# Attention: the sums over keys in bursts of four key blocks, three buffers of probabilities, one mask row

### Which function is being tuned?

```python
xn = layer_norm(x, norm_w, norm_b)
q, k = (xn @ q_w + q_b), (xn @ k_w + k_b)          # split into 16 heads of 32
att = jnp.einsum('bnhl,bmhl->bnmh', q, k)
mask = src_mask.reshape(Bx, 1, Tx, 1)
att = att + (1.0 - mask) * -1000000.0
att = jax.nn.softmax(att, axis=2)
v = ((xn @ v_w + v_b) * src_mask[:, :, None]).reshape(Bx, Tx, H, -1)
y = jnp.einsum('bnmh,bmhl->bnhl', att, v).reshape(Bx, Tx, Dx)
```

### What was edited?

The weighing runs in every fourth unit, four key blocks in a row, instead of two key blocks in every second unit. The probabilities have three buffers, and the exponential of unit u waits for the turning of unit u-3 instead of u-2. The raw mask row has one buffer instead of two; its reload waits until GpSimd has made the mask terms from it.

```diff
@@ -633,8 +633,8 @@
         GROUPS = B * H // HG
         k, q = ring("k", 2 * HG, [P, T]), ring("q", 2 * HG, [P, T])
         v = ring("v", 2, [P, TT, HG, DH])
-        mrow, mneg = ring("mrow", 2, [P, T]), ring("mneg", 2, [P, T])
-        sm, nmax, pr = ring("sm", 2, [P, T]), ring("nmax", 2, [P, 1]), ring("pr", 2, [P, T])
+        mrow, mneg = sb("mrow", [P, T]), ring("mneg", 2, [P, T])
+        sm, nmax, pr = ring("sm", 2, [P, T]), ring("nmax", 2, [P, 1]), ring("pr", 3, [P, T])
         psums = sb("psums", [P, 4, HG, 2])
         pT = ring("pT", 2 * HG, [P, 2, T])
         rden = sb("rden", [P, HG, 2])
@@ -679,9 +679,9 @@
                              ).then_inc(v_in[c % 2].handle, 16)
 
             def load_mask(b):
-                if b >= 2:
-                    w(sp, "shifted", (b - 1) * PER_BATCH)
-                sp.dma_start(mrow[b % 2][:], io["mask0"][b:b + 1, :].broadcast_to([P, T])).then_inc(mask_in[b % 2].handle, 16)
+                if b >= 1:
+                    w(sp, "mneg_ready", b)
+                sp.dma_start(mrow[:], io["mask0"][b:b + 1, :].broadcast_to([P, T])).then_inc(mask_in[b % 2].handle, 16)
 
             def store_y(b):
                 w(sp, "y_ready", (b + 1) * PER_BATCH // PAIRS)
@@ -714,7 +714,7 @@
                 pool.wait_ge(mask_in[b % 2].handle, mask_in[b % 2].at(16 * (b // 2 + 1)))
                 if b >= 2:
                     w(pool, "shifted", (b - 1) * PER_BATCH)
-                nc.gpsimd.tensor_scalar(mneg[b % 2][:], mrow[b % 2][:], 1.0, 1.0e6, ALU.subtract, ALU.mult
+                nc.gpsimd.tensor_scalar(mneg[b % 2][:], mrow[:], 1.0, 1.0e6, ALU.subtract, ALU.mult
                                         ).then_inc(s["mneg_ready"].handle, 1)
 
         @block.tensor
@@ -738,7 +738,7 @@
                     if u >= 1:
                         w(pe, ("left_taken", "right_taken")[half], u)
                     for m in range(4 * half, 4 * half + 4):
-                        last = nc.tensor.transpose(TP[:, m * P:(m + 1) * P], pr[u % 2][:, m * P:(m + 1) * P], ident[:])
+                        last = nc.tensor.transpose(TP[:, m * P:(m + 1) * P], pr[u % 3][:, m * P:(m + 1) * P], ident[:])
                     last.then_inc(s["turned"].handle, 1)
 
             def weigh(g, m):
@@ -773,9 +773,9 @@
                     scores(u + 3)
                 if u < U:
                     turn(u)
-                if u >= PAIRS and u // PAIRS <= G and u % 2 == 1:
-                    weigh(u // PAIRS - 1, u % PAIRS - 1)
-                    weigh(u // PAIRS - 1, u % PAIRS)
+                if u >= PAIRS and u // PAIRS <= G and u % 4 == 3:
+                    for m in range(u % PAIRS - 3, u % PAIRS + 1):
+                        weigh(u // PAIRS - 1, m)
                 if u >= 2 * PAIRS and u % PAIRS == 1:
                     turn_back(u // PAIRS - 2)
 
@@ -841,12 +841,12 @@
 
             for u in range(U):
                 w(act, "shifted", u + 1)
-                if u >= 2:
-                    w(act, "turned", 2 * u - 2)
+                if u >= 3:
+                    w(act, "turned", 2 * u - 4)
                 if u % PAIRS == 0 and u >= 4 * PAIRS:
                     w(act, "y_ready", u // PAIRS - 3)
                 c, pair, j, second = place(u)
-                nc.scalar.activation(pr[u % 2][:], sm[u % 2][:], ACT.Exp, bias=nmax[u % 2][:, 0:1], scale=-1.0,
+                nc.scalar.activation(pr[u % 3][:], sm[u % 2][:], ACT.Exp, bias=nmax[u % 2][:, 0:1], scale=-1.0,
                                      accum_out=psums[:, u // PAIRS % 4, j, second:second + 1]).then_inc(s["exped"].handle, 1)
                 if u >= 1:
                     take_left(u - 1)
```

### What did one profiled run look like?

One profiled execution on the slowest core, in us unless ns is written; L12 is line 12 of the kernel. 1 busy time (PEld: TensorE's weight loads), 2 busy tenths in 40 slices (PEclk: granted clock), 3 DMA queues, 4 the chain that ended last, 5 costly groups with the idle time before them and its releaser, 6 DMA issues. The chain is left out here.

```text
span 6635.1 us, 86376 instructions
## 1 busy us (share of the span) xinstructions
PE 5586.8 (84%) x30592; PEld 3543.3 (53%) x30592; DVE 4664.3 (70%) x5664; ACT 4230.4 (64%) x6243; POOL 2482.7 (37%) x1098
## 2 busy tenths in 40 slices
PE   6999999997897578999578888887999578888884
PEld 2446666664443543444466666663444366666662
DVE  2329999995322544554799999994554599999993
ACT  1218888884111424554798998982555599999992
POOL 0000000000000000000599999991000299999995
PEclk9999999998998789999799999999999799999997
DMA  5344424323323343333555565552333555655554
GB/s 202 146 134 95 96 65 100 76 56 115 138 99 117 138 165 121 142 144 148 164 152 156 160 161 158 157 141 104 142 143 130 163 160 155 158 152 154 154 151 171
DMA packets 598091, 909.84 MB, mean 137 GB/s; under 512 B 104473, under 2 KB 243865, under 8 KB 597157
## 3 DMA queue, kind: packets, MB, share of 16 engines
q1 hardware_dynamic: 586212, 879.10, 44.4%
q0 software_dynamic: 5120, 16.78, 0.7%
q10 hardware_dynamic: 6336, 8.52, 0.4%
HBM read 577.82 MB, written 326.39 MB: 136 GB/s over the span
## 5 line engine op out<-in xcount | busy, mean ns | idle before, releaser
L1624 POOL TENSOR_TENSOR scan_hC<-scan_h,scan_Crep 128x1024 f32<-128x1024 f32 x1024 | 2395.0, 2371 | 2619.5 <-DVE scan_h L1857 2594.7
L1788 ACT ACTIVATE scan_a<-scan_dt,scan_A 128x512 f32<-128x512 f32 x2048 | 1368.9, 697 | 94.0 <-DVE scan_h L1857 76.7
L1658 PE MATMUL scan_y<-ident,scan_hC 128*128 128x128 f32 x8192 | 1112.0, 279 | 294.8 <-POOL scan_hC L1624 289.9
L1658 PEld LDWEIGHTS scan_y<-ident,scan_hC 128*128 128x128 f32 x8192 | 902.2, 141 | 682.4 <-POOL scan_hC L1624 634.5
L1857 DVE TENSOR_TENSOR_SCAN scan_h<-scan_a,scan_carry,scan_h 128x512 f32<-128x512 f32 x1024 | 1216.8, 1260 | 17.9 <-ACT scan_a L1788 14.9
L1857 DVE TENSOR_TENSOR_SCAN scan_h<-scan_a,scan_h 128x512 f32<-128x512 f32 x1024 | 1155.5, 1200 | 59.2 <-ACT scan_a L1788 58.5
L1764 ACT COPY scan_h<-scan_drive 128x1024 f32<-128x1024 f32 x1024 | 1042.2, 1018 | 164.6 <-PE scan_drive L1646 152.5
L1646 PE MATMUL scan_drive<-scan_Bd,scan_dT 128*128 128x256 f32 x4096 | 749.7, 305 | 130.0 <-ACT scan_h L1764 79.0
L1646 PEld LDWEIGHTS scan_drive<-scan_Bd,scan_dT 128*128 128x128 f32 x4096 | 557.7, 192 | 183.3 <-issue 96.3
L791 DVE CUSTOM_DVE_ANT_0 att_sm<-att_S,att_mneg 128x1024 f32<-128x1024 f32 x512 | 622.1, 1215 | 15.0 <-POOL att_mneg L717 14.8
L849 ACT ACTIVATE att_pr<-att_sm,att_nmax 128x1024 f32<-128x1024 f32 x512 | 590.5, 1153 | 56.3 <-DVE att_nmax L791 44.0
(11 more groups left out here) (162 smaller groups left out, 5967.4 us busy)
## 6 DMA issues: line engine op xcount, KB each, us to landing
scan_dT<-scratch_dtuT SPq DMA_DIRECT2D x512, 256.0 KB, 5.5
scratch_dtuT<-ssmin_dT SPq DMA_DIRECT2D x128, 512.0 KB, 3.5
scan_Crep<-scratch_bc SPq DMA_DIRECT2D x64, 1024.0 KB, 9.1
att_q<-scratch_q_split SPq DMA_DIRECT2D x256, 128.0 KB, 4.3
att_k<-scratch_k_split SPq DMA_DIRECT2D x256, 128.0 KB, 4.5
scratch_uD<-ssmin_uD SPq DMA_DIRECT2D x64, 512.0 KB, 3.4
scratch_z<-ssmin_zt SPq DMA_DIRECT2D x128, 256.0 KB, 2.1
scratch_dt<-ssmin_dt SPq DMA_DIRECT2D x64, 512.0 KB, 2.6
```

Source lines behind the costliest of these rows:

```text
L1624: nc.gpsimd.tensor_tensor(hC[k % 2][:], of, Crep[:, 2 * p:2 * p + 2, :], ALU.mult).then_inc(s["scaled"].handle, 1)
L1658: last = nc.tensor.matmul(y[j][:, t, :], hC[k % 2][:, i, t * P:(t + 1) * P], ident[:], start=(p == 0 and i == 0 and t == 0), stop=False, i ...
L1788: nc.scalar.activation(a[(2 * k + i) % 3][:], dt[j][:], ACT.Exp, scale=A[:, m, 2 * p + i:2 * p + i + 1]).then_inc(s["decayed"].handle, 1)
```

### What were the times without the change?

| | |
|---|---|
| median of 3 runs | 6635.8 us (6633.12 to 6639.58) |
| profiled execution, span | 6635.1 us |
| attention, first to last transpose of probabilities | 493.2 to 1539.1 us |
| TensorE matmuls busy, whole span | 84% |
| VectorE busy, whole span | 70% |
| ScalarE busy, whole span | 64% |

### Faster or slower?

Change in run time: +1.1%.

The changed kernel takes 6716.46 us (median of 4 runs, 6701.04 to 6718.18) against 6637.69 us (median of 4, 6633.12 to 6642.19): the ratio is 1.0111, with a 95% interval of 1.0094 to 1.0127. By the medians it is slower by 79 us; the interval allows 62 to 84 us.

A forecast was written before the change was run, and what follows sets the result against it. VectorE, which can't be far enough ahead, starves at each burst and is otherwise the pace: 14.8 us plus 1.6 and 1.0 idle make 17.4 for eight units against 16.3, 70 us more over 64 groups; 6708 us, 6670 to 6750.

The forecast's parts named there:

- The total: Time of the whole changed kernel: 6708 us, 6670 to 6750, 70 us of it added in attention; chance of slower 0.83.
- The lead that VectorE can have: In attention VectorE has 3.6 us of work against TensorE's path of 5.1 to 5.2, so starves about 1.6 us.
- The burst with the division: At one burst in two, VectorE's division by the sums (0.6 us with its reciprocal) leaves 1.0 us of starving.
- VectorE's own work: VectorE's work for eight attention units, without its idle time: 14.8 us.
- The switch saved: TensorE in attention switches once less between transposes and weighing in four units, saving at most 0.3 us.
- The other side: If TensorE's total alone counts and buffers absorb starving, 0.3 us saved in 128 bursts gives 6600 us; faster: chance 0.12.

### Why was the prediction right, and which of its terms were off?

The main cause is that the bursts make VectorE starve while TensorE weighs, and then make TensorE wait for VectorE, so that two engines that overlapped take turns in bounding the kernel. In a group of eight units VectorE idled 1.50 us before (18.3 of 200 us, groups of 16.37 us) and idles 2.86 us with the bursts (32.5 of 200 us, groups of 17.59 us). With the bursts alone the kernel took 6714.37 us, as slow as the whole change (6716.46); with the bursts put back and the buffers kept it took 6641.69 us, ratio 1.0008 to the kernel before (interval 0.9999 to 1.0018).

- **The total.** 6708 us, with 6670 to 6750, was forecast, and 6716.46 measured. The loss was put at 70 us, from 17.4 us for eight units against 16.3; added to the 6635.8 us of the kernel before that is 6706 us and not 6708. Measured are 17.59 us against 16.37, from one division of VectorE to the next, and 1.22 x 64 = 78 us; the whole of attention says the same (1123.9 and 1045.8 us).
- **The lead that VectorE can have.** The forecast took from the order of the program that after the shift which releases the scores, VectorE has only two right copies and two shifts until it needs the transposes behind the burst. The timeline of the changed kernel shows that order, and an idle time of 1.57 us at the burst without the division, where about 1.6 was forecast. It had put the burst of four at 1.85 us to the next scores; it takes 1.87. With all eight key blocks in one burst, the same reckoning gave 3.3 us idle, and 3.29 was measured (6746.18 us in all, although there were half as many bursts).
- **The burst with the division was mis-sized.** The forecast let the whole 0.6 us of the reciprocal and the division count against the idle time, and gave 1.0 us; 1.27 was measured. Two things make up the difference. From the end of the shift that releases the scores to the idle time, VectorE has 4.05 us of work here and 3.59 at the other burst, 0.46 more and not 0.6 (1401.95 to 1406.00, and 1410.84 to 1414.43). And TensorE's path from there to the turned tile is 5.32 us in place of 5.17: the second half of the transposes waits for the right copy that the division delays (2.5 us in 200 us, 11 times 0.2, where the kernel before has no such wait), and it is 1.19 us from the start of these transposes to the burst (1402.57 to 1403.76) and 0.97 at the other one (1411.53 to 1412.50). The forecast had used 1.04 for both. The idle time missed by 0.27 us in each of 64 groups, 17 us in all.
- **VectorE's own work was put a little too high**, at 14.8 us for eight units. Measured are 17.59 - 2.86 = 14.7 us, 0.1 less or 6 us over the 64 groups; and the group before was 16.37 and not 16.3 us, which is another 4. These two small errors take back more than half of the 17 us, which is luck; what is left is about the 8 us by which 78 exceeds 70.
- **The switch saved.** It was put at no more than 0.3 us in four units and left out of the sum. With the bursts, the burst of four takes 1.87 us to the next scores where two bursts of two took 1.00 each, which saves 0.13; and one unit fewer has 1.04 us from its transposes to what follows, where the others have 0.79, which saves 0.25. So some 0.4 us of TensorE's time in four units was freed, and nothing came of it: in the units between the bursts TensorE waits for VectorE's shift in any case (17.2 us of waiting by the weight loads of the scores in 200 us).
- **The other side**, that the buffers absorb the starving and the saved switch makes 6600 us, fell. The engines wait for each other at the tiles in PSUM, of which there are one TP and two buffers of S. The third buffer of probabilities is in SBUF, ahead of the point where the engines wait, and as forecast it did nothing that could be measured, nor did the single mask row.
- **It isn't the length of a run without tiles.** With two key blocks in each of two adjoining units and none in the next two, no run of weighing is longer than before, and the kernel still took 6691.13 us, ratio 1.0082; VectorE idles 1.40 us at the pair of heavy units without the division.
- **Who sets the pace.** With VectorE's right copy cut from 512 to 256 columns (688 to 422 ns; a quarter of the keys is then left out of the sums), the kernel with the bursts fell from 6714.37 to 6652.51 us, and the kernel before only from 6638.34 to 6632.2 us (ratio 0.9989). In the kernel before, TensorE bounds, busy 197.69 of 200 us; with the bursts, VectorE does between them and TensorE during them.

The Trainium skill, Perfetto Trace Analysis, Optimization Strategy, says that consistent bubbles on the engine that should be saturated can mean that there isn't enough SBUF or PSUM for the next tile. Here a 1.27 and a 1.57 us bubble repeat on VectorE in each group of eight units. The trace fits that in part: a third SBUF buffer changed nothing (6716.46 us with it, 6714.37 without), and the waits are at PSUM tiles, VectorE's for the turned tile and TensorE's for the shift that frees a tile of scores. No run here had more PSUM for scores or turned tiles, nor scores placed further ahead in TensorE's program, so that deeper PSUM buffers would make the bursts free is argued and not shown.

### What carries over to other kernels?

When two engines work through a small ring in a fixed order, find how much work the second still has between the release that the first needs and the tile that it waits for next; what the first engine's path to that tile exceeds this by is idle time of the second, and here it was not won back in the light units, as the same ring held the first one there. Batching saved a switch (0.4 us in four units here) but made the load uneven (1.3 to 1.6 us idle for each batch). Of the placements measured, the most even was the fastest: two key blocks in every second unit, against two and two, four in every fourth and eight in every eighth. One key block in every unit, with twice the switches, was not run. A buffer added elsewhere in the chain, as the third one of probabilities, doesn't make the ring deeper.

### What else the runs showed of the hardware

- The weighing is nearly linear in its length: 1.00 us for two key blocks, 1.87 for four and 3.60 for eight, each to the start of the next scores. That is about 0.87 us for two more blocks and 0.13 us once. The 0.13 us is less than the 0.25 us by which the transposes ahead of a burst take longer to what follows (1.04 against 0.79 us).
- Halving the width of VectorE's copy out of PSUM from 512 to 256 columns takes it from 688 to 422 ns. If the rest of its time goes with the width, an estimate from these two is that some 0.16 us of it don't.
- The stages ahead of attention, whose code is the same in all kernels, end at different times: the first transposes start at 493.2 us before, 498.8 in the changed kernel and 500.4 in the one with the bursts alone. In 100 to 200 us the mean granted clock was 0.85 in the first and 0.81 in the other two, a mix of the levels 1.2 and 2.4 GHz, with PE busy 70 to 72 us of the 100; in 200 to 300 us it was 1.00 (2.4 GHz) in all three, PE busy throughout. Differences of a few microseconds between kernels here are read from the attention stretch, not from the whole.
